# First columns of the recurrence's states by another engine, and value heads evicted in pairs

**Profile.** How to read it: one execution, slowest core, us unless ns; L and a number is a source line. 1 busy time by engine, 2 the same in 40 slices (tenths; PEclk the granted TensorE clock), 3 DMA queues, 4 the chain that set the end, 5 groups by cost and what they waited for, 6 DMA issues and landing times.

```text
span 421.2 us, 7289 instructions; the slowest of 8 cores (418.9 to 421.2 us)
## 1 busy us (share of the span) xinstructions
PE 404.9 (96%) x2714; PEld 357.3 (85%) x2714; DVE 294.5 (70%) x582; ACT 216.4 (51%) x525; POOL 27.8 (7%) x31
## 2 busy tenths in 40 slices
PE   8999989999898999999999999998999999999996
PEld 6668867777666688889899999987899999999996
DVE  1854368999999547727577676866687887589742
ACT  3534241222123435615777766774777777579730
POOL 0000053333131000000000000000000000000000
PEclk9999998999999999999999999999999999999999
DMA  7999576577748311213144335452153343714401
GB/s 221 334 328 343 180 207 187 173 222 205 213 150 218 115 53 51 97 58 100 44 153 149 102 110 189 154 153 98 50 157 140 105 152 114 226 65 160 140 2 50
DMA packets 20657, 62.80 MB, mean 149 GB/s; under 512 B 2064, under 2 KB 3216, under 8 KB 20624
## 3 DMA queue, kind: packets, MB, share of 16 engines
q1 hardware_dynamic: 19984, 61.63, 46.7%
q10 hardware_dynamic: 640, 0.72, 0.7%
HBM read 61.29 MB, written 1.05 MB: 148 GB/s over the span
## 4 chain that ended last, share of the span: by engine, by line
PE 68%; DVE 13%; DMA 10%; ACT 4%; issue 3%; SPq 1%; DVEq 0%
PE psum L1521 15%; PE psum L1470 14%; PE psum L971 12%; DMA r_v_rep<-v_home 7%; PE psum L1487 4%; PE psum L1506 3%; DMA r_td<-in_td 3%; PE psum L415 3%; PE psum L431 3%; DVE r_inflow L828 2%; PE psum L1041 2%; PE psum L458 2%; DVE r_m L838 2%; PE psum L446 2%; DVE r_sx L838 2%
## 5 line engine op out<-in xcount | busy, mean ns | idle before, releaser
L339 DVE TENSOR_TENSOR w_lo<-raw,w_hi 128x1024 fp32r<-128x1024 f32 x60 | 72.6, 1222 | 6.5 <-ACT w_hi L333 3.1
L333 ACT ACTIVATE w_hi<-raw 128x1024 fp32r<-128x1024 f32 x60 | 62.2, 1055 | 0.0
L1470 PE MATMUL psum<-a_h_hi,w_hi 128*128 128x256 f32 (+1 forms) x192 | 57.5, 300 | 1.7 <-ACT a_h_hi L1308 1.3
L1521 PE MATMUL psum<-a_c_hi,w_hi 128*128 128x256 f32 x192 | 54.4, 283 | 0.9 <-DVE a_c_lo L343 0.7
L1470 PE MATMUL psum<-a_h_hi,w_lo 128*128 128x256 f32 (+1 forms) x192 | 54.0, 281 | 0.0
L1521 PE MATMUL psum<-a_c_hi,w_lo 128*128 128x256 f32 x192 | 53.7, 280 | 0.0
L1521 PE MATMUL psum<-a_c_lo,w_hi 128*128 128x256 f32 x192 | 53.6, 279 | 0.0
L1470 PE MATMUL psum<-a_h_lo,w_hi 128*128 128x256 f32 (+1 forms) x192 | 52.5, 281 | 0.0
L446 PE MATMUL psum<-r_ctx,whole 128*128 128x256 f32 x160 | 40.7, 387 | 0.7 <-DMA whole<-in_weights 0.6
L458 PE MATMUL psum<-raw,r_ctx 128*128 128x256 f32 x160 | 40.6, 388 | 0.5 <-ACT r_gate L752 0.5
L1470 PEld LDWEIGHTS psum<-a_h_hi,w_hi 128*128 128x128 f32 x192 | 36.3, 189 | 3.4 <-ACT a_h_hi L1308 1.7
(11 more groups left out here) (182 smaller groups left out, 846.3 us busy)
## 6 DMA issues: line engine op xcount, KB each, us to landing
raw<-in_weights SPq DMA_DIRECT2D x78, 512.0 KB, 3.6
whole<-in_weights SPq DMA_DIRECT2D x18, 512.0 KB, 12.9
r_v_rep<-v_home SPq DMA_DIRECT2D x32, 256.0 KB
r_ctx<-in_ctx SPq DMA_DIRECT2D x1, 512.0 KB, 6.4
v_home<-r_gate SPq DMA_DIRECT2D x4, 128.0 KB
out<-x SPq DMA_DIRECT2D x2, 256.0 KB, 2.0
r_mix_td<-in_mix_td SPq DMA_DIRECT2D x1, 448.0 KB, 10.9
x<-in_x ACTq DMA_DIRECT2D x1, 256.0 KB, 3.8
```

What stands on the lines that cost most here:

```text
L333: nc.scalar.activation(w_high[slot][:, :], raw[slot][:, :], ACT.Copy).then_inc(w_hi, 1)
L339: nc.vector.tensor_tensor(w_low[slot][:, :], raw[slot][:, :], w_high[slot][:, :].bitcast(F32), ALU.subtract).then_inc(w_lo, 1)
L1470: mm = nc.tensor.matmul(dst, wp[a][:, off + c * P:off + c * P + P], src[b][:, c, 0:width], start=n == 0, stop=n == len(order) - 1)
L1521: mm = nc.tensor.matmul(out_bank(c), wp[a][:, PIECE + c * P:PIECE + c * P + P], src[b][:, :], start=first and c % 2 == 0 and i == 0, stop= ...
```

**Starting point.**

| | us |
|---|---|
| median of 4 runs | 423.16 (421.63 to 463.18) |
| profiled execution, its own time | 422.97 |
| its span, slowest core | 421.2 (cores 418.9 to 421.2) |
| TensorE busy | 404.9 (96%) |
| VectorE busy | 294.5 (70%) |
| ScalarE busy | 216.4 (51%) |
| GpSimd busy | 27.8 (7%) |

**Reference program.**

```python
def step(s, rkvw):                       # the recurrence over 128 tokens
    r_t, k_t, v_t, w_t = rkvw
    a = k_t[..., :, None] * v_t[..., None, :]
    out = jnp.einsum('bhi,bhij->bhj', r_t, u * a + s)
    s = a + w_t[..., :, None] * s
    return (s, out)
s0 = state[:, 2:2 + s_].reshape(b, h, s_, s_)
_, out = jax.lax.scan(step, s0, rkvw)
...
kh = (kv_in @ wk + bk).reshape(b, t, H, K)     # cross-attention, 2 x 16 heads
vh = (kv_in @ wv + bv).reshape(b, t, H, K)
```

**Change tried.** GpSimd's sixteen copies of first columns go to ScalarE: the first two behind the first pair of values, each later one between the evictions of two steps of the recurrence. GpSimd keeps its two sets of four products, now without copies between them. The two sequences of a value pair now fill the two halves of bank 7; one bias product of 512 columns (the bias read twice by a broadcast) opens the bank for both, for pair 0 closes it, and one eviction of 512 columns empties it. Keys are left as they are, and so are the values of the last 12 heads.

```diff
-    def early_value_out(act, u):
+    def early_pair_out(act, pair):
+        act.wait_ge(v_mm, 2 * pair + 2)
+        nc.scalar.activation(v_s[pair][:, :, :], V_PAIR, ACT.Copy).then_inc(v_out, 2)
...
         if c == 0:
             wait_early(pe, unit)
-            if u:
+            if u and s == 0:
                 pe.wait_ge(v_out, u)
-        nc.tensor.matmul(V_B, ctx[:, c, s * L:s * L + L], early(unit)[:, c * 2 * K:c * 2 * K + 2 * K],
-                         start=c == 0, stop=False)
-        if c == C - 1 and u:
-            early_value_bias(pe, u)
+                pair_bias(pair, True)
+        mm = nc.tensor.matmul(V_PAIR[:, s, :], ctx[:, c, s * L:s * L + L], early(unit)[:, c * 2 * K:c * 2 * K + 2 * K],
+                              start=u == 0 and c == 0, stop=u > 1 and s == 1 and c == C - 1, skip_group_check=True)
...
+    def pair_bias(pair, first):
+        return nc.tensor.matmul(V_PAIR, pair_sel[:, pair, :], v_bias[:, :].unsqueeze(1).broadcast_to([P, GB, 2 * K]),
+                                start=first, stop=not first, skip_group_check=True)
...
# GpSimd
-        pool.wait_ge(rows_loaded, 16)
-        pool.wait_ge(td_mm, 1)
-        for u in range(NU):
-            c, q = divmod(u, NJ)
-            if u >= 2:
-                pool.wait_ge(scanned, (u - 1) * 2)
-            nc.gpsimd.tensor_copy(inflow[u % 2][:, :, :, 0], state0[:, c, q * JQ:q * JQ + JQ, :]).then_inc(first_set, 1)
-            if u == 1:
...                              (four products ruk, as after)
-            if u == 2:
...                              (four products diag, as after)
+        pool.wait_ge(mixed, len(MIXES))
+        for k in range(C):
+            pool.wait_ge(proj_out, 3 * C + k + 1)
+            pool.wait_ge(uk_ready, k + 1)
+            nc.gpsimd.tensor_tensor(ruk[k], ruk[k], seqs(r_t, k), ALU.mult).then_inc(ruk_ready, 1)
+        for k in range(C):
+            pool.wait_ge(sums_out, k + 1)
+            nc.gpsimd.tensor_tensor(og[:, k, :], og[:, k, :], v_t[:, k, :], ALU.mult).then_inc(diag_ready, 1)
# ScalarE
+        def first_column(u):
+            c, q = divmod(u, NJ)
+            if u >= 2:
+                act.wait_ge(scanned, (u - 1) * 2)
+            nc.scalar.activation(inflow[u % 2][:, :, :, 0], state0[:, c, q * JQ:q * JQ + JQ, :], ACT.Copy
+                                 ).then_inc(first_set, 1)
...
-        s.early_value_out(act, 1)
+        s.early_pair_out(act, 0)
         act.wait_ge(zero_ready, 1)
         nc.scalar.activation(decay[:, :, :, 0], zeros[:, :, :], ACT.Copy).then_inc(zeroed, 1)
+        for u in range(2):
+            first_column(u)
...
-            for kind, head in recur_outs(u):
-                outs[kind](act, head)
+            if u:
+                for kind, head in recur_outs(2 * u - 2):
+                    outs[kind](act, head)
+            if u >= 2:
+                first_column(u)
+            if u:
+                for kind, head in recur_outs(2 * u - 1):
+                    outs[kind](act, head)
```

More of the change, by code:

```diff
@@ L251, in weights_and_keys @@
     K_B, V_B = [psum[:, i, 0:T] for i in (6, 7)]
+    V_PAIR = psum[:, 7, :].rearrange("p (s k) -> p s k", s=GB)
     const_loaded, cols_loaded = sem("const_loaded"), sem("cols_loaded")
@@ L392, in value_out, with value_soon_out @@
         nc.vector.tensor_copy(v_s[u // 2][:, u % 2, :], V_B).then_inc(v_out, 1)
-    def early_value_out(act, u):
+    def value_soon_out(act, u):
         act.wait_ge(v_mm, u + 1)
         nc.scalar.activation(v_s[u // 2][:, u % 2, :], V_B, ACT.Copy).then_inc(v_out, 1)
+    def early_pair_out(act, pair):
+        act.wait_ge(v_mm, 2 * pair + 2)
+        nc.scalar.activation(v_s[pair][:, :, :], V_PAIR, ACT.Copy).then_inc(v_out, 2)
     def wait_weights(pe, unit):
@@ L455, in early_value, with first_pair_bias @@
             wait_early(pe, unit)
-            if u:
+            if u and s == 0:
                 pe.wait_ge(v_out, u)
-        nc.tensor.matmul(V_B, ctx[:, c, s * L:s * L + L], early(unit)[:, c * 2 * K:c * 2 * K + 2 * K],
-                         start=c == 0, stop=False)
-        if c == C - 1 and u:
-            early_value_bias(pe, u)
[L463 to L468, removed]
+                pair_bias(pair, True)
+        mm = nc.tensor.matmul(V_PAIR[:, s, :], ctx[:, c, s * L:s * L + L], early(unit)[:, c * 2 * K:c * 2 * K + 2 * K],
+                              start=u == 0 and c == 0, stop=u > 1 and s == 1 and c == C - 1, skip_group_check=True)
+        if c == C - 1 and u != 1:
+            mm.then_inc(v_mm, 1)
+    def pair_bias(pair, first):
+        return nc.tensor.matmul(V_PAIR, pair_sel[:, pair, :], v_bias[:, :].unsqueeze(1).broadcast_to([P, GB, 2 * K]),
+                                start=first, stop=not first, skip_group_check=True)
+    def first_pair_bias(pe):
+        pe.wait_ge(sel_ready, 1)
+        pe.wait_ge(v_bias_lo, 1)
+        pair_bias(0, False).then_inc(v_mm, 1)
     def wait_banks(pe, heads):
@@ L476, in weights_and_keys @@
                   const=const, const_loaded=const_loaded, ones_e=ones_e, ctx_mm=ctx_mm, f2_mm=f2_mm,
-                  f_bias=f_bias, V_B=V_B, early=early, early_key=early_key, early_value=early_value, early_value_out=early_value_out,
+                  f_bias=f_bias, V_B=V_B, early=early, early_key=early_key, early_value=early_value, value_soon_out=value_soon_out, early_pair_out=early_pair_out,
                   load_early=load_early, wait_early=wait_early, fk_mm=fk_mm, fr_mm=fr_mm, fv_mm=fv_mm, ident=ident, k_out=k_out, k_s=k_s, key=key,
@@ L480, in weights_and_keys @@
                   kv_low=kv_low, load_unit=load_unit, low=low, norm_vec=norm_vec, cols_loaded=cols_loaded,
-                  o_mm=o_mm, og=og, parts=parts, place_keys=place_keys, early_value_bias=early_value_bias, prepare_biases=prepare_biases, prepare_selection=prepare_selection, prepare_key_bias=prepare_key_bias, prepare_table=prepare_table, clear_words=clear_words, proj_mm=proj_mm,
+                  o_mm=o_mm, og=og, parts=parts, place_keys=place_keys, first_pair_bias=first_pair_bias, prepare_biases=prepare_biases, prepare_selection=prepare_selection, prepare_key_bias=prepare_key_bias, prepare_table=prepare_table, clear_words=clear_words, proj_mm=proj_mm,
                   q_bias=q_bias, s_mm=s_mm, sel_ready=sel_ready, split_high=split_high,
@@ L600, in recurrent_programs, with recur_outs @@
     RECUR_PRODUCTS = [min(PRODUCTS, PRODUCTS * max(p - AHEAD, 0) // NP) for p in range(NP + READ_LAG + 1)]
-    def recur_outs(u):
+    def recur_outs(p):
         ends = [(kind, head, C * n + C - 1) for n, (kind, head) in
                 enumerate([("g", 1), ("g", 2), ("g", 3), ("v", 2)] + [(kind, head) for head in RECUR_HEADS for kind in "kv"])]
-        low, high = (RECUR_PRODUCTS[2 * v] for v in (max(u - 1, 0), u))
-        if u == NU:
+        low, high = (RECUR_PRODUCTS[max(v, 0)] for v in (p, p + 1))
+        if p == 2 * NU - 2:
             high = PRODUCTS
@@ L663, in gpsimd @@
         s.prepare_key_bias(pool)
-        pool.wait_ge(rows_loaded, 16)
-        pool.wait_ge(td_mm, 1)
-        for u in range(NU):
-            c, q = divmod(u, NJ)
-            if u >= 2:
-                pool.wait_ge(scanned, (u - 1) * 2)
-            nc.gpsimd.tensor_copy(inflow[u % 2][:, :, :, 0], state0[:, c, q * JQ:q * JQ + JQ, :]).then_inc(first_set, 1)
-            if u == 1:
[L672 to L676, removed]
-            if u == 2:
-                for k in range(C):
-                    pool.wait_ge(sums_out, k + 1)
-                    nc.gpsimd.tensor_tensor(og[:, k, :], og[:, k, :], v_t[:, k, :], ALU.mult).then_inc(diag_ready, 1)
+        pool.wait_ge(mixed, len(MIXES))
[6 more added lines that the diff above has]
+            nc.gpsimd.tensor_tensor(og[:, k, :], og[:, k, :], v_t[:, k, :], ALU.mult).then_inc(diag_ready, 1)
     def scalar(act):
@@ L718, in scalar @@
         nc.scalar.activation(th_g, BB[1][0:DM, :], ACT.Tanh).then_inc(rank_tanh, 1)
-        s.early_value_out(act, 0)
         s.key_out(act, 2)
@@ L752, in gate_out @@
             nc.scalar.activation(gate[:, c, :], GATE_B[c % 2], ACT.Silu).then_inc(proj_out, 1)
-        outs = {"k": s.key_out, "v": s.early_value_out, "g": lambda _, c: gate_out(c)}
+        outs = {"k": s.key_out, "v": lambda _, u: s.early_pair_out(act, u // 2) if u % 2 else None, "g": lambda _, c: gate_out(c)}
         for u in range(NU):
@@ L768, in scalar @@
         s.prepare_table(act, ACT.Sqrt)
-        for kind, head in recur_outs(NU):
+        for kind, head in recur_outs(2 * NU - 2):
             outs[kind](act, head)
@@ L778, in scalar @@
         s.split_high(act, "recur", 0)
-        s.early_value_out(act, 16)
         s.key_out(act, 17)
@@ L784, in scalar @@
                                  scale=col(V_GNW, c)).then_inc(gn_affine, 1)
-        s.early_value_out(act, 17)
+        s.early_pair_out(act, 8)
         s.split_high(act, "wo", 0)
@@ L793, in scalar @@
         nc.scalar.activation(c_std, C_VAR_B, ACT.Sqrt, bias=EPS).then_inc(c_dev, 1)
```

(7 more changed lines are left out.)

**Estimate beforehand.** TensorE was taken to set the time behind the recurrence, VectorE in it. Terms of -0.2, +0.2 and half of 1.5 gave about +0.7 us, so 423.8 us, range 421.3 to 425.7.

**Outcome.** Slower: a run takes 5.0% more time than it did.

| | before | after |
|---|---|---|
| median | 423.97 (421.63 to 463.18, 10 runs) | 445.63 (444.55 to 446.62, 7 runs) |
| ratio | | 1.0503, interval 1.0451 to 1.0554 |
| profiled execution, its own time | 422.97 | 444.55 |
| its span, slowest core | 421.2 | 442.8 |

The record doesn't say which chip gave this result, nor whether both kernels ran on the same one.

What follows compares the result with a forecast made beforehand.

Steps and rivals of the forecast that it cites:

- the end of the kernel: Behind the recurrence, one 512-column bias product (about 0.22 to 0.24 us) replaces two of 0.12; ten pairs save at most 0.2 us.
- GpSimd's copies do not slow VectorE: In the recurrence, where VectorE sets the pace, the copies do not lengthen its operations; removing them frees little, no size given.
- the first wait for a gate: Start of the recurrence: TensorE's 2.10 us idle goes, but returns as over 4 us between gate product 3 and value 2.
- the step that failed: Behind the pause ahead of value 2, slow TensorE makes VectorE wait up to 1.5 us longer; half of that was summed.
- The row of 1.85 us: VectorE's wait at 71.39 us in the kernel before, for a sum behind value head 2's first products: 1.85 us.
- the sum had 0.7: Net change for the whole kernel: -0.2 + 0.2 + half of 1.5, about +0.7 us.
- ScalarE's longer work ahead of the exponentials: Before the first projection, the wider eviction and two first columns add about 0.6 us; some 0.2 us are lost.
- Its way to the other side: Start of the recurrence: GpSimd's products about 2.5 us earlier; 1.85 us and one more go, 420.4 us; over 0.5% faster: 0.16.

**Why the prediction was wrong.**

The measured 445.63 us, 1.0503 times the kernel before, is in the main a stretch of 160 us in which TensorE was granted 0.81 of its clock (between the levels of 1.2 and 2.4 GHz) on at least one pair of cores in every one of 14 executions. In the profiled one it lasts from 79 to 239 us on four cores and from 81 to 242 us on two; these six took 441.1 to 442.8 us, the two cores that had no such stretch 423.4 and 422.1 us. So about 20 of the 22 us are this clock (442.7 against 422.6 us, the medians of the cores with and without it over the 14 executions), and about 2.3 us are the change itself (422.6 against 420.3 us, the median core of the profiled execution before). Whether the change also brings the clock is not shown; that is taken up below.

Point by point:

- The prediction said that the end of the kernel gains hardly anything, as one bias product of 512 columns costs what two of 256 do. That holds: the wide product took 0.23 us at full clock against 0.12 us for a narrow one, and with the value pairs alone the cores without the stretch took 420.7 us, not less than the 420.1 us of the kernel before.
- It said that GpSimd's copies do not slow VectorE, so moving them frees little. With the first columns moved alone the cores without the stretch took 422.6 us against 420.1, and with the whole change but gate 3 evicted ahead of the copy 421.0 us: nothing was gained in either.
- It said that the first wait for a gate goes, but that gate 3, now evicted behind a first column and so behind the fourth scan, would hold value head 2 back to about 69.1 us and leave TensorE idle for over 4 us. That mechanism is right: the trace has the start at 68.42 us and 3.66 us of idle. With the eviction of gate 3 put ahead of that copy the idle time went, the cores without the stretch fell from 423.5 to 420.8 us on one chip, and the kernel from 1.0095 to 1.0010 times the kernel before. So most of what the change costs there is the place of this one eviction.
- The first part of the step that failed is the price of this late value head. The prediction charged it only through a slow clock behind the pause, "up to 1.5 us", and put half of that into the sum. But the lateness costs VectorE time at full clock too: with TensorE kept busy through the pause by idle products, VectorE waited 1.9 us for the sum on seven of eight cores, where the cores of the kernel before that ran at full clock waited 0.16 us, and the whole kernel took 421.9 us on the cores without the stretch against 420.1. The half clock behind the pause (0.50 from 68.4 to 74.5 us on core 0) comes on top, up to 3.89 us in all. The row of 1.85 us that the prediction compared with came from a core that had just had a half clock itself. The term should have been 1.7 to 2.0 us and not 0.75. Like for like the change cost 2.3 us in the result and 3.4 and 3.8 us on two other chips, where the sum had 0.7.
- It counted 0.2 us for ScalarE's longer work ahead of the exponentials. They ended at 33.03 us instead of 32.95 and nothing waited.
- Its way to the other side had GpSimd's earlier products contend less with VectorE. They didn't: on core 0 the four first scans took 4.32 us beside them instead of 2.87 on core 2 of the kernel before, and the weighing behind them 2.28 instead of 1.26, which uses up what the next products and scans gained (1.27 and 1.26 us instead of 2.33 and 2.28).
- The larger part of the step that failed is the clock behind the pause. Its price was put as "up to 1.5 us more", as if the clock, once back, stayed. It was back at 74.5 us, and 4 us later it went to 0.81 for 160 us. That was worth 20 us and was not in the sum, in the range or among the rivals. The trace of the kernel before holds no such stretch; that one of its four times was 463 us was the only hint that the clock can do more than dip.

Does the low clock belong to the change? These runs don't show it.

What speaks for the change: in the measurement that gave the result the changed kernel had the stretch in 14 of 14 executions, and at most one of the ten of the kernel before can have had it. But whether both ran on the same chip isn't recorded.

What speaks against it: on two other chips, with both kernels side by side, the changed kernel had the stretch on 2 of 40 and 2 of 44 core pairs and the kernel before on 16 of 52 and on none of 100. On the first of these the changed kernel's median was 427.42 us and that of the kernel before 441.70 us. So the 5% isn't a constant of the change, and the chip matters more than the kernel. What was there on every chip is the smaller part, 2.3 to 3.8 us on the cores without the stretch, with a ratio of 1.0095 (1.0064 to 1.0126) where the clock disturbed least.

That TensorE's pause starts the stretch isn't shown either. On one chip the kernels without the pause (the changed kernel with the gate put ahead, or with the pause filled) had it on 1 of 80 core pairs, and the kernels with one on 43 of 208. But 40 of the 43 fell on the two kernels in which GpSimd still copies the first columns. The fair comparison, with all copies on ScalarE, is 3 of 44 (the first columns alone, 3 of 11 executions) against 1 of 80 (1 of 20 executions), which can be chance, and the unaltered changed kernel was not measured on that chip. The kernel before with its own pause removed ran only on a chip where the kernel before had no stretch in 100 pairs. Nor does the length of the pause tell: in the profiled execution of the value pairs alone the four cores that went to 0.81 had been idle for 1.8 to 3.1 us and the other four for 1.7 to 2.2 us, and in the profiled execution of the changed kernel the pair that stayed at full clock had 3.1 and 3.8 us and a half clock behind each. The wide bias product is not needed for the stretch: with two narrow ones 6 of 24 core pairs had it.

Left open, then: why every execution of the changed kernel in the result had the stretch. Of the small part, 1.1 us (420.8 against 419.7 us with the gate put ahead) has no single owner in these runs.

**What to carry to other kernels.**

Moving a small copy to another in-order queue also moves everything that stands behind it in that queue: look up what the copy waits for (here a scan) and which eviction behind it frees another engine. A late start of one engine costs the engine that waits for it even at full clock (1.7 us here); the granted clock behind an idle stretch of TensorE comes on top. Before a row is taken as the base of a sum, look whether it is the same on the other cores: the wait of 1.85 us was there on four of eight. And before a ratio of some per cent is believed, compare the spans of cores without the low clock, beside the kernel before and on more than one chip, since one pair at 0.81 sets the time of all eight cores.

**What the runs showed of the hardware.**

- A third level of the granted clock, 0.81, always on both cores of a pair (0 and 1, 2 and 3, 4 and 5, 6 and 7). In the two traces that hold it, it lasts 160 us (79 to 239, 81 to 242 and 69 to 228 us) and ends while the matmuls go on at the same density. A few pairs had a mean clock of 0.81 over a whole execution (0.814 and 473 us in one of the changed kernel), so 160 us is not its only length. The Trainium skill ("TensorE: Matmul & The Clock Gate", section "Seeing it yourself") describes the level as 13/16 of 2.4 GHz for a whole die while the load lasts; that it goes by pairs, and the end after 160 us, are what these traces show in its place.
- In both traces cores enter it together, whatever each did before. In the changed kernel cores 0 to 3 went to 0.81 within 0.3 us of each other at 78.5 us, though their clock was back at full at 74.5 us (cores 0 and 2) and 72.9 us (1 and 3); cores 6 and 7 followed at 80.6 to 80.8 us, and core 6 had had no half clock at all. With the value pairs alone four cores of both dies went at 68.6 to 68.9 us, 4.6 us behind core 2's restart at 64.4 us, and none of the four had dipped to 0.50.
- A pause of 3.1 to 3.8 us was followed by a clock of 0.50 on seven of the eight cores of the profiled execution of the changed kernel, for 3 to 7 us; the eighth core, with 2.6 us, had none. The kernel before had pauses of 1.5 to 2.1 us; the half clock came on four of the five cores with 2.1 us and on none of the other three.
- GpSimd's products slow VectorE wherever they stand. Started early, they meet the first four scans and the weighing behind them: the scans took 4.2 to 4.4 us on the eight cores instead of 2.4 to 3.4, the weighing 2.28 us on seven of them instead of 1.26; started late, as in the kernel before, they met two inflows and two scans, which took 2.33 and 2.28 us instead of 1.27 and 1.26. Taking a wait of 2.1 us away by starting these products sooner, in the kernel before, gave a ratio of 1.0001.
